# Column halves, a second queue and another order of loads at the two seams of a transformer kernel

## The chip, the cores and the metric

The kernel runs on one core of a Trainium2 chip. The metric is the time of one execution on the device, in microseconds (us); for several runs it is their median.

## What is computed

The input x has 16 sequences of 512 tokens with 256 channels, in float32. First comes a block of attention with 16 heads of 16 channels whose softmax runs over the heads (axis 1), with a residual and a layer norm. Then come two layers of local attention (8 heads of 64 channels, windows of 128 tokens) and a gated MLP, with a residual and a layer norm at the end.

```
# first block
q = (x @ Wq.T + bq), k = ..., v = ...              # 16 heads of 16
scores = einsum("bqnd,bknd->bnqk", q, k) / sqrt(16)
attn = softmax(scores, axis=1)                     # over the heads
x = layernorm(x + (attn @ v) @ Wo.T + bo)
# two layers
for l in range(2):
    h = shift_token(x);  q, k, v = split(h @ wqkv[l], 3)
    q, k = rotary_xpos(l2norm(q) * q_scale[l], l2norm(k) * k_scale[l])
    x = x + local_attention(q, k, v) @ wo[l]
    h = layernorm(shift_token(x)) * ln_g + ln_b
    a, g = split(h @ w1[l] + b1[l], 2)
    x = x + (a * gelu(g)) @ w2[l] + b2[l]
out = layernorm(x_before_layers + x)
```

## The kernel before

The program has two stages, each a block in which every engine has its own list of instructions; a block ends when all engines, and the DMAs it waits for, are done. `head_attention` does the first block of attention, `layers` does both layers. Semaphores order the engines; each engine works through its list in the order in which it is written, and so does each queue of DMAs. SP issues all DMAs. The change touches the start of each stage, its seam.

**The start of the heads.** Per sequence the heads make xT (x transposed on PE), project it into q and k in two halves of 128 channels each (`ot` 0 and 1), and split q and k into three bf16 parts that add up to the float32 value (`parts`, named a_parts in the trace; ACT writes a part at L310, PE subtracts it at L477). The scores need the parts side by side on other partitions, so that one bf16 matmul of 128 rows adds the eight products that matter (`TERMS`). This is the packing: `pack` (L198 to L203) copies with 8 DMAs one half `ot` of q or k from 128 partitions to tiles `qk8` (a_q, a_k), each DMA to 16 partitions, 128 KB. A sequence is packed with 4 times 8 DMAs. The attention then runs over 16 units per sequence, a query tile of 128 times a key tile of 128 (unit u has query tile u // 4, key tile u % 4): PE makes the scores of 16 heads (L513), DVE takes the largest (L399), PE subtracts it (L523), ACT makes the exponentials (L352). The scores of unit u + 1 are issued in unit u. For all sequences but the first, projection and packing run in the units of the sequence before; for the first they stand alone. Ahead of the first packing SP issues the loads of the first layer's weights (`start_layer_loads`, `load_raw`: w_o, w_w, raw_weights, 2.8 MB in all) and of the second sequence's x. PE waits ahead of the first scores for all 32 packing DMAs (L506 to L508).

**The start of the layers.** SP issues 5 loads of the second layer's small weights, the rotary tables (b_base_tab), 8 rows of scales, and then the first sequence's x (L902 to L912). ACT rounds the projection weights raw_weights to fp32r in one instruction (`split_high`, L1116), DVE subtracts what was rounded from what was read (`split_low`, L1261): a high and a low part, three column blocks of 512 for q, k and v. POOL sets tiles to constants and cuts the masks; ACT, DVE and PE wait for all 14 of these instructions. PE transposes the first tile of x (L1412), ACT evacuates it (L1051 to L1055), DVE makes its low part (L1267 to L1270), PE projects q, k and v (L1434), ACT squares q and k (L1083, L1085), DVE multiplies the tables with the scales (L1280, both layers, 8 instructions) and then q and k with the tables (`rot_products`, L1216 to L1224), POOL makes the norms, DVE scales k (`scale_k`, L1228), and PE transposes q and k (L1528, L1532).

## Time and profile before

| | |
|---|---|
| three runs | 4290.41, 4290.5, 4295.36 us; median 4290.5 |
| the profiled execution | 4285.34 us, its span 4283.6 |
| PE, DVE, ACT, POOL busy | 93%, 73%, 67%, 51% of the span |
| stage of the heads | 0 to 1468 us of the span |
| stage of the layers | 1468 us to the end |

All times in the rows below are microseconds from the start of the span of the profiled execution. A row of the timeline reads: start, length, engine, line, operation, tile written <- tiles read, shape, how many instructions the row merges, and in brackets how long the engine stood idle before it and what ended that. "SPq" is SP issuing DMAs; its rows tell when they were issued, not when they landed.

### The profile page before, as it was taken

The page shows a single profiled execution, that of the slowest core. Times are in us where ns is not written, and L with a number is a line of the kernel's source. Part 1 is how long each engine was busy: PE and PEld are TensorE (multiplying, and loading weights), DVE is VectorE, ACT ScalarE, POOL GpSimd, SP SyncE. Part 2 cuts the span into 40 slices and gives each one's busy share as a digit, 9 for nine tenths or more (in the row PEclk, how much of TensorE's full clock was granted, in tenths as well). Part 3 has the DMA queues.
Part 4 walks back from the last instruction along what each step waited for, and adds up shares of the span by engine and source line. Part 5 has one row for each costly group of instructions (what it writes and reads, how often), then busy time and mean ns, then how long its engine had stood idle before and what let it go on. Part 6 is the DMA issues. An engine that isn't in the chain of part 4 may idle for free.

```text
span 4283.6 us, 95669 instructions
## 1 busy us (share of the span) xinstructions
PE 3974.8 (93%) x36004; PEld 3284.9 (77%) x36064; DVE 3120.1 (73%) x7348; ACT 2876.3 (67%) x7337; POOL 2199.3 (51%) x2168
## 2 busy tenths in 40 slices
PE   6999999999999679999999999999999999999997
PEld 4777777777777568888888888877878788888876
DVE  4999999999999666666666666666666766666665
ACT  3666666666666467676767676766676767676665
POOL 4999999999999623333333333333333333333332
PEclk9999999999999899999999999999999999999999
DMA  5543445444543100000000000000000000000000
GB/s 109 71 69 63 68 69 77 63 64 71 72 65 52 49 29 14 14 17 19 17 14 17 19 17 14 17 32 17 22 19 29 19 24 19 29 19 24 19 24 25
DMA packets 175104, 159.25 MB, mean 37 GB/s; under 512 B 22194, under 2 KB 173620, under 8 KB 174644
## 3 DMA queue, kind: packets, MB, share of 16 engines
q1 hardware_dynamic: 174644, 153.13, 19.1%
q8 instruction: 287, 4.70, 0.5%
q14 instruction: 173, 1.42, 0.1%
HBM read 52.40 MB, written 25.17 MB: 18 GB/s over the span
## 4 chain that ended last, share of the span: by engine, by line
PE 16%; issue 16%; ACT 15%; DVE 14%; POOL 5%; SPq 0%; POOLq 0%; DMA 0%; DVEq 0%; ACTq 0%
PE b_X L1434 4%; PE b_S L1454 3%; DVE b_S L1246 3%; PE b_M L1556 3%; ACT b_p L1194 3%; ACT b_hn L1077 2%; ACT L1162 2%; PE b_M L1547 2%; DVE b_ss L1220 2%; DVE b_qT L1235 2%; ACT b_g L1162 2%; DVE b_kT L1235 2%; POOL b_rstd L1035 1%; PE b_F L1582 1%; PE b_S L1464 1%
## 5 line engine op out<-in xcount | busy, mean ns | idle before, releaser
L352 ACT ACTIVATE a_p<-a_S 128x512 f32<-128x512 f32 x1024 | 528.8, 604 | 266.8 <-PE a_S L523 266.8
L399 DVE TENSOR_REDUCE a_half_max<-a_S 128x128 f32<-128x1024 f32 x512 | 603.0, 1219 | 139.0 <-PE a_S L513 133.1
L252 POOL TENSOR_TENSOR a_z<-a_p 128x1024 f32<-128x1024 f32 x256 | 604.0, 2359 | 148.6 <-ACT a_p L352 148.6
L1194 ACT ACTIVATE b_p<-b_S,b_nb 128x256 f32<-128x256 f32 (+1 forms) x1024 | 443.8, 445 | 329.2 <-DVE b_nb L1246 329.2
L1434 PE MATMUL b_X<-b_wqkv,b_hT 128*128 128x512 f32 x2304 | 649.2, 417 | 1.3 <-DVE b_hT L1270 1.3
L1503 PE MATMUL b_F<-b_hnT,b_w 128*128 128x256 f32 (+1 forms) x4224 | 584.6, 287 | 5.6 <-issue 5.6
L1503 PEld LDWEIGHTS b_F<-b_hnT,b_w 128*128 128x128 f32 (+1 forms) x4224 | 532.8, 187 | 18.4 <-issue 5.9
L1434 PEld LDWEIGHTS b_X<-b_wqkv,b_hT 128*128 128x128 f32 x2304 | 417.3, 190 | 100.2 <-issue 21.8
L971 POOL TENSOR_TENSOR b_t<-b_t 128x512 f32<-128x512 f32 x128 | 165.1, 1290 | 627.0 <-DVE b_t L1218 627.0
L416 DVE TENSOR_TENSOR a_p<-a_p,a_O 128x1536 f32<-128x1536 f32 x256 | 446.1, 1743 | 3.1 <-ACT a_O L326 3.1
L1255 DVE TENSOR_SCALAR b_a<-b_F,w_b 128x256 f32<-128x256 f32 (+1 forms) x384 | 183.4, 477 | 346.0 <-ACT b_g L1105 346.0
L1582 PE MATMUL b_F<-w_w,b_a 128*128 128x256 f32 x1536 | 362.3, 386 | 70.0 <-DVE b_a L873 68.5
L1246 DVE CUSTOM_DVE_ANT_0 b_S<-b_S,b_mask,b_rn 128x256 f32<-128x256 f32 (+1 forms) x1024 | 400.1, 452 | 1.2 <-PE b_S L1454 1.2
L1582 PEld LDWEIGHTS b_F<-w_w,b_a 128*128 128x128 f32 x1536 | 283.5, 191 | 118.4 <-DVE b_a L873 82.0
L1200 ACT ACTIVATE b_PT<-b_S 128x1024 f32<-128x1024 f32 (+1 forms) x256 | 235.3, 919 | 188.0 <-PE b_S L1464 188.0
L513 PE MATMUL a_S<-a_q,a_k 128*128 128x128 bf16 x4096 | 334.5, 221 | 16.4 <-DMA a_k<-a_parts 15.7
L1035 POOL TENSOR_TENSOR b_rstd<-b_ve,c_half 128x1 f32<-128x1 f32 x128 | 69.7, 545 | 543.8 <-DVE b_ve L1347 543.8
L523 PE MATMUL a_S<-a_nm,c_identr 128*128 128x512 f32 x1024 | 310.2, 425 | 37.6 <-DVE a_nm L403 35.6
L255 POOL TENSOR_TENSOR a_z<-a_z 128x512 f32<-128x512 f32 x256 | 330.9, 1293 | 20.1
L260 POOL TENSOR_TENSOR a_p<-a_p,a_zi 128x512 f32<-128x512 f32 x256 | 327.1, 1278 | 1.3 <-ACT a_zi L320 1.3
L555 PE MATMUL a_YZ<-a_z,c_ident 128*128 128x128 f32 x2048 | 324.7, 281 | 0.5 <-DVE a_r L412 0.5
L523 PEld LDWEIGHTS a_S<-a_nm,c_identr 128*128 128x128 f32 x1024 | 175.7, 188 | 185.5 <-DVE a_nm L403 157.7
(153 smaller groups left out, 8601.3 us busy)
## 6 DMA issues: line engine op xcount, KB each, us to landing
a_q<-a_parts SPq DMA_DIRECT2D x256, 128.0 KB, 5.1
a_k<-a_parts SPq DMA_DIRECT2D x256, 128.0 KB, 5.0
a_x<-in_x SPq DMA_DIRECT2D x16, 512.0 KB, 4.0
a_xr<-in_x SPq DMA_DIRECT2D x64, 128.0 KB, 5.1
x_after_heads<-a_n SPq DMA_DIRECT2D x64, 128.0 KB, 5.0
b_x<-x_after_heads SPq DMA_DIRECT2D x16, 512.0 KB, 4.1
x_after_layer<-b_xo SPq DMA_DIRECT2D x32, 256.0 KB, 2.3
b_x<-x_after_layer SPq DMA_DIRECT2D x16, 512.0 KB, 4.2
```

What stands on the lines that cost most here:

```text
L252: nc.gpsimd.tensor_tensor(z8[:], e[:, 0:8], e[:, 8:16], ALU.add).then_inc(s_zt, 1)
L255: nc.gpsimd.tensor_tensor(z4[u % 4][:], z8[:, 0:4], z8[:, 4:8], ALU.add).then_inc(s_zt, 1)
L352: nc.scalar.activation(probs[u % NE][:, hs], S[:, hs], ACT.Exp, scale=HDIM ** -0.5).then_inc(s_exp, 1)
L399: nc.vector.tensor_reduce(out=half_max[:, half], in_=S[:, 8 * half:8 * half + 8].rearrange("p h q -> p q h"), axis=AX.X, op=ALU.max, negat ...
L416: nc.vector.tensor_tensor(e, e, ZI.unsqueeze(1).to_broadcast([P, DVE_HEADS, P]), ALU.mult).then_inc(s_p, 1)
L513: last = nc.tensor.matmul(S[:, h], k8[:, h % JH, h // JH, kt * P:(kt + 1) * P], q8[:, h % JH, h // JH, qt * P:(qt + 1) * P], start=(h % 4 ...
L523: nc.tensor.matmul(S[:, 4 * b:4 * b + 4], identr[:], negmax[u % 2][:].unsqueeze(1).to_broadcast([P, 4, P]), start=False, stop=True, skip_g ...
L1194: last = nc.scalar.activation(probs[hf][:, i, keys(w_)], SB[:, i, keys(w_)], ACT.Exp, bias=nb[hf][:, i:i + 1], scale=-1.0, accum_out=rs[w_ ...
L1246: last = nc.vector.tensor_tensor_reduce(out=SB[:, i, cols], in0=SB[:, i, cols], in1=hidden_keys, scale=rn[w_ % 2][:, h:h + 1], scalar=LARG ...
L1434: last = nc.tensor.matmul(X[i][:], hT_of(k, a), wqkv[:, b, k, i * INNER:(i + 1) * INNER], start=(k == 0 and (a, b) == PART_PAIRS[0]), stop ...
L1503: last = nc.tensor.matmul(F[i % 2][0:size, part], w1[:, a, k, col:col + size], hnT[:, b, k, hf * 2 * P:(hf + 1) * 2 * P], start=(k == 0 an ...
L1582: last = nc.tensor.matmul(F[1][:, t], a_sb[h][:, c, t * P:(t + 1) * P], W[layer(-d)]["w2"][:, c], start=(c == 0), stop=(c == CHUNKS - 1))
```

## The change

At the first seam, x of the second sequence is asked for first, then come the packing DMAs, then the weights. The packing of the first sequence is made in column halves (256 of 512 columns, `FIRST` and `REST`): q's first half with 8 DMAs of both `ot` (128 KB), k's first half with 8 DMAs of 64 KB on SP for `ot` 0 and 8 on ACT's queue for `ot` 1, then k's and q's second halves with 8 DMAs of 128 KB each. The first scores wait for the first halves, unit 2 for the rest of k, unit 8 for the rest of q. ACT waits for the rest before it overwrites `parts` with the second sequence's.

At the second seam, x is asked for first, then tables and scales, then the second layer's weights. The split of the projection weights is made in three column blocks, on ACT and on DVE; the third block's low part comes after the low part of xT. PE, ACT and DVE wait for 3 constants instead of 14 at the start, and for the weights and the rest of the constants later. The tables of the second layer are made after `rot_products` of the first tile; the scale rows (srow) lie in another tile (b_oU), which is free till later.

```
         sp.wait_ge(s_bo, 5)
...
+        sp.wait_ge(s_pt, CT)
+        load_x(1)
+        sp.wait_ge(s_part, part_count(0, 1, 2))
+        first_pack(sp, 0, slice(0, CT), FIRST, s_first)
+        sp.wait_ge(s_part, part_count(0, 2, 2))
+        first_pack(sp, 1, slice(0, 1), FIRST, s_first)
+        sp.wait_ge(s_part, part_count(0, 3, 2))
+        first_pack(sp, 1, slice(0, CT), REST, s_rest)
+        first_pack(sp, 0, slice(0, CT), REST, s_rest)
         if W0 is not None:
             start_layer_loads(sp, W0, w, 0, s_w0)
             load_raw(sp, raw, w, 0, s_w0)
-        sp.wait_ge(s_pt, CT)
-        load_x(1)
-        for i in range(4):
-            pack(0, 0, i)
...
+    def first_pack(engine, which, ots, cols, signal):
+
+        for t, (of_k, of_q) in enumerate(TERMS):
+            part = of_k if which else of_q
+            engine.dma_start(qk8[0][which][16 * t:16 * t + 16, :, ots, cols], parts[which][:, part, ots, cols]
+                             ).then_inc(signal[which], 16)
...
                 act.wait_ge(s_pt, 8 * n + 3 + i)
+                if n == 1:
+                    act.wait_ge(s_rest[which], PACKED_REST)
...
+        act.wait_ge(s_part, part_count(0, 3, 2))
+        first_pack(act, 1, slice(1, CT), FIRST, s_first)
         act.wait_ge(s_pz, 3)
...
+                for which in range(2) if n == 0 else []:
+                    pe.wait_ge(s_first[which], PACKED_FIRST[which])
+            if n == 0 and b == 0 and u in (TILES // 2, UNITS // 2):
+                pe.wait_ge(s_rest[1 if u == TILES // 2 else 0], PACKED_REST)
...
-        split_high(0)
-        act.wait_ge(s_w, WEIGHTS)
-        act.wait_ge(s_c, 14)
+        src, high, _ = split_weights(0)
+        for i, signal in enumerate((s_first_high, s_first_high, s_high)):
+            cols = slice(i * INNER, (i + 1) * INNER)
+            nc.scalar.activation(high[:, :, cols], src[:, :, cols], ACT.Copy).then_inc(signal, 1)
+        act.wait_ge(s_c, READY)
...
-        pe.wait_ge(s_w, WEIGHTS)
-        pe.wait_ge(s_c, 14)
+        pe.wait_ge(s_c, READY)
         tile_parity["next"] = 0
         transpose_h(-1, -1, 3, 1)
         projection_ready(0, 0)
+        pe.wait_ge(s_first_split, 1)
         project(0, s_q)
+        pe.wait_ge(s_first_split, 2)
         project(1, s_k)
+        pe.wait_ge(s_split, 1)
         project(2, s_v)
+        pe.wait_ge(s_w, WEIGHTS)
```

What SP issues at the first seam, after the rows of biases (a_x is the second sequence's x). Before:

```order
L697 DMA w_o<-in_wo 128x4x256
L697 DMA w_w<-in_w 128x6x256
L697 DMA w_b<-in_b 128x12
L697 DMA w_g<-in_ln_g 128x2
L697 DMA w_b<-in_ln_b 128x2
L691 DMA raw_weights<-in_wqkv 128x2x1536
L188 DMA a_x<-in_x 128x4x256 [waits a_proj_psum]
L202 DMA a_q<-a_parts 16x8x512 [waits a_part]
```

And with the change:

```order
L201 DMA a_x<-in_x 128x4x256 [waits a_proj_psum]
L192 DMA a_q<-a_parts 16x16x256 [waits a_part]
L192 DMA a_q<-a_parts 16x16x256 x7
L192 DMA a_k<-a_parts 16x8x256 [waits a_part]
L192 DMA a_k<-a_parts 16x8x256 x7
L192 DMA a_k<-a_parts 16x16x256 [waits a_part]
L192 DMA a_k<-a_parts 16x16x256 x7
L192 DMA a_q<-a_parts 16x16x256 x8
L723 DMA w_o<-in_wo 128x4x256
```

The 2.8 MB of weights moved from ahead of the packing to behind it, and each packing DMA copies rows of 256 columns instead of 512. (ACT issues 8 more of the form a_k<-a_parts 16x8x256, between its last a_parts and its first a_v.)

What DVE does at the second seam, from its first instruction there (b_t and b_X are q and k before rotation and the projections in PSUM). Before:

```order
L1261 TENSOR_TENSOR b_wqkv<-raw_weights,b_wqkv 128x3072 [waits b_weights_high,b_constants]
L1267 TENSOR_TENSOR b_hT<-b_X,b_hT 128x128 [waits b_hT_evacuated]
L1268 TENSOR_TENSOR b_hT<-b_X,b_hT 128x128
L1270 TENSOR_TENSOR b_hT<-b_X,b_hT 128x1
L1280 TENSOR_TENSOR b_tab<-b_base_tab,b_t 128x256 [waits b_weights]
L1280 TENSOR_TENSOR b_tab<-b_base_tab,b_t 128x256 x3
L1280 TENSOR_TENSOR b_base_tab<-b_base_tab,b_t 128x256 [waits b_tables]
L1280 TENSOR_TENSOR b_base_tab<-b_base_tab,b_t 128x256 x3
L1216 TENSOR_TENSOR b_t<-b_X,b_tab 128x512 [waits b_squares,b_tables]
```

And with the change:

```order
L1320 TENSOR_TENSOR b_wqkv<-raw_weights,b_wqkv 128x2x512 [waits b_first_weights_high] x2
L1300 TENSOR_TENSOR b_hT<-b_X,b_hT 128x128 [waits b_hT_evacuated,b_constants]
L1301 TENSOR_TENSOR b_hT<-b_X,b_hT 128x128
L1303 TENSOR_TENSOR b_hT<-b_X,b_hT 128x1
L1320 TENSOR_TENSOR b_wqkv<-raw_weights,b_wqkv 128x2x512 [waits b_weights_high]
L1310 TENSOR_TENSOR b_tab<-b_base_tab,b_oU 128x256 [waits b_tables_and_scales_loaded]
L1310 TENSOR_TENSOR b_tab<-b_base_tab,b_oU 128x256 x3
L1249 TENSOR_TENSOR b_t<-b_X,b_tab 128x512 [waits b_squares,b_tables]
```

The split moved apart around the low part of xT, and the second layer's tables (b_base_tab written) went from ahead of the first rotation to behind its last instruction, ahead of the scaling of k.

## Rows read from the trace of the kernel before

**Rows 1.** The page: busy time, share of the span and instructions of each engine.

```profile
PE 3974.8 (93%) x36004; PEld 3284.9 (77%) x36064; DVE 3120.1 (73%) x7348; ACT 2876.3 (67%) x7337; POOL 2199.3 (51%) x2168
```

**Rows 2.** Stretches of the first seam: PE, PEld, DVE, ACT, POOL, PEclk, DMA share, GB/s.

```profile
38.00:43.00 5.00, 0.01 (x1) 0.00 (x0) 0.00 (x0) 0.66 (x2) 0.00 (x0) 1.00 1.15 151
43.00:53.70 10.70, 0.00 (x0) 0.01 (x1) 0.00 (x0) 0.00 (x0) 0.00 (x0) 0.50 0.96 125
53.70:63.50 9.80, 7.38 (x44) 6.02 (x44) 5.44 (x6) 2.06 (x4) 2.86 (x2) 0.50 0.01 2
```

**Rows 3.** Timeline of the first seam.

```profile
20.73 10.52 SPq L202 DMA_DIRECT2D a_q<-a_parts  x16
...
25.45 0.69 ACT L310 ACTIVATE a_parts<-a_B,a_bq 128x512 bf16<-128x512 f32 x1 [0.48 <-PE a_B L477]
...
31.29 10.31 SPq L202 DMA_DIRECT2D a_k<-a_parts  x16
...
33.56 0.69 ACT L310 ACTIVATE a_parts<-a_B,a_bk 128x512 bf16<-128x512 f32 x1 [0.48 <-PE a_B L477]
...
53.72 1.86 PE L513 MATMUL a_S<-a_q,a_k 128*128 128x128 bf16 x16 [15.71 <-DMA a_k<-a_parts]
...
65.65 1.86 PE L513 MATMUL a_S<-a_q,a_k 128*128 128x128 bf16 x16
...
78.20 0.67 ACT L310 ACTIVATE a_parts<-a_B,a_bq 128x512 bf16<-128x512 f32 x1
```

**Rows 4.** DMA of 26 to 50 us, when only packing was moved.

```profile
DMA packets 3996, 3.64 MB, mean 152 GB/s; under 512 B 443, under 2 KB 3996, under 8 KB 3996
```

**Rows 5.** The tile a_q in 1042 to 1068 us: its DMAs from issue to landing.

```profile
DMA to landing us min/median/max: 3.3/4.8/6.0
```

**Rows 6.** DMA of 2023.1 to 2023.9 us (b_hs, rows of 512 B): packets, MB, share.

```profile
q1 hardware_dynamic: 128, 0.06, 28.3%
```

**Rows 7.** DMA of 2025.4 to 2028.2 us (b_x, rows of 1 KB): packets, MB, share.

```profile
q1 hardware_dynamic: 522, 0.52, 61.0%
```

**Rows 8.** Timeline of the second seam.

```profile
1468.26 0.38 SPq L697 DMA_DIRECT2D w_o<-in_wo  x1
1468.27 2.76 ACT L1116 ACTIVATE b_wqkv<-raw_weights 128x3072 fp32r<-128x3072 f32 x1 [2.21 <-PEq L1614]
...
1473.76 3.36 DVE L1261 TENSOR_TENSOR b_wqkv<-raw_weights,b_wqkv 128x3072 fp32r<-128x3072 f32 x1 [8.33 <-POOL b_mask L1005]
...
1475.30 0.43 SPq L899 DMA_DIRECT2D b_x<-x_after_heads  x1
...
1480.00 0.66 PE L1412 MATMUL b_X<-c_ident,b_x 128*128 128x128 f32 x2 [16.78 <-DMA b_x<-x_after_heads]
...
1481.79 1.42 DVE L1280 TENSOR_TENSOR b_tab<-b_base_tab,b_t 128x256 f32<-128x256 f32 x4
...
1481.93 6.74 PE L1434 MATMUL b_X<-b_wqkv,b_hT 128*128 128x512 f32 x18 [1.27 <-DVE b_hT L1270]
...
1485.60 0.69 DVE L1216 TENSOR_TENSOR b_t<-b_X,b_tab 128x512 f32<-128x512 f32 x1 [0.91 <-ACT b_sq L1083]
...
1490.44 0.21 DVE L1224 TENSOR_SCALAR b_ssc<-b_ss 128x16 f32<-128x16 f32 x1
...
1492.38 0.69 DVE L1228 TENSOR_TENSOR b_t<-b_t,b_rn 128x512 f32<-128x512 f32 x1 [1.72 <-POOL b_rn L990]
```

**Rows 9.** DMA issues of 1468 to 1480.5 us: KB each, median us to landing.

```profile
w_w<-in_w SPq DMA_DIRECT2D x1, 768.0 KB, 5.8
b_base_tab<-in_tab SPq DMA_DIRECT2D x1, 512.0 KB, 5.2
b_x<-x_after_heads SPq DMA_DIRECT2D x1, 512.0 KB, 4.6
b_t<-in_q_scale SPq DMA_DIRECT2D x2, 32.0 KB, 4.3
```

**Rows 10.** The page: issues of b_x over the whole span.

```profile
b_x<-x_after_heads SPq DMA_DIRECT2D x16, 512.0 KB, 4.1
```

More of the change, by code:

```diff
@@ L114, in head_attention @@
     s_pack = [[sem(f"packed_{n}{i}") for n in "qk"] for i in range(2)]
+    s_first = [sem(f"first_packed_{n}") for n in "qk"]
+    s_rest = [sem(f"rest_packed_{n}") for n in "qk"]
     s_S = sem("scores")
@@ L506, in scores_bank @@
             if u == 0 and b == 0:
-                for of in s_pack[par]:
-                    pe.wait_ge(of, PACKED * (r + 1))
+                for of in s_pack[par] if n else []:
+                    pe.wait_ge(of, PACKED * (r + par))
+                for which in range(2) if n == 0 else []:
+                    pe.wait_ge(s_first[which], PACKED_FIRST[which])
+            if n == 0 and b == 0 and u in (TILES // 2, UNITS // 2):
+                pe.wait_ge(s_rest[1 if u == TILES // 2 else 0], PACKED_REST)
             qt, kt = u // TILES, u % TILES
@@ L746, in layers @@
     t2 = [sb(f"t2{i}", [P, LHEADS, LDIM]) for i in range(2)]
-    srow = [t2[0][:, 4 * i:4 * i + 4] for i in range(LAYERS)]
     ss = sb("ss", [P, 2 * LHEADS])
@@ L761, in layers @@
     oU = sb("oU", [P, IH, P])
+    srow = [oU[:, 2 * i:2 * i + 2].rearrange("p a (b d) -> p (a b) d", d=LDIM) for i in range(LAYERS)]
     oT = sb("oT", [P, IH, P])
@@ L784, in layers @@
     s_tab = sem("tables")
+    s_scales = sem("tables_and_scales_loaded")
+    s_first_high, s_first_split = sem("first_weights_high"), sem("first_weights_split")
     s_x = [sem(f"x_loaded{i}") for i in range(2)]
@@ L837, in layers @@
     s_stored = [sem(f"stored{i}") for i in range(2)]
-    WEIGHTS = 16 * (LAYER_LOADS + 1 + 8)
+    WEIGHTS, SCALES = 16 * LAYER_LOADS, 16 * (1 + 8)
+    READY, MASKS, FILLED = 3, 11, 14
     block = ctx.enter_context(nc.Block())
@@ L900, in load_x @@
                          ).then_inc(s_x[par], 16)
[L902 to L904 removed]
+        load_x(0, 0, 0, 0)
+        sp.dma_start(base_tab[:], w["tab"].rearrange("(t p) k d -> p t k d", p=P)).then_inc(s_scales, 16)
         for layer in range(LAYERS):
@@ L907, in _ @@
                 row = w[name][layer]
-                sp.dma_start(srow[layer][:, 2 * i], row.partition_broadcast(P)).then_inc(s_w, 16)
+                sp.dma_start(srow[layer][:, 2 * i], row.partition_broadcast(P)).then_inc(s_scales, 16)
                 swapped = w[name + "_swapped"][layer]
-                sp.dma_start(srow[layer][:, 2 * i + 1], swapped.partition_broadcast(P)).then_inc(s_w, 16)
-        load_x(0, 0, 0, 0)
+                sp.dma_start(srow[layer][:, 2 * i + 1], swapped.partition_broadcast(P)).then_inc(s_scales, 16)
+        start_layer_loads(sp, W[1], w, 1, s_w)
         def one(n, par, r, layer):
@@ L992, in _ @@
         nc.gpsimd.memset(zero_col[:], 0.0).then_inc(s_c, 1)
+        for i in range(2):
+            nc.gpsimd.memset(hT1[i][:].bitcast(F32), 0.0).then_inc(s_c, 1)
         nc.gpsimd.memset(three_halves[:], 1.5).then_inc(s_c, 1)
@@ L1006, in _ @@
                                     base=0, pattern=[[1, P]], channel_multiplier=-1).then_inc(s_c, 1)
+        for i in range(2):
+            nc.gpsimd.memset(a_sb[i][:], 1.0).then_inc(s_c, 1)
+        nc.gpsimd.memset(hs[:], 0.0).then_inc(s_c, 1)
         rotate(0)
@@ L1125, in _ @@
         evacuate_v(0, 0)
+        act.wait_ge(s_w, WEIGHTS)
         def one(n, par, r, layer):
@@ L1271, in low_hT, with tables @@
                                     ).then_inc(s_hTl, 1)
-        dve.wait_ge(s_c, 14)
-        split_low(0)
-        low_hT(-1, 3)
-        dve.wait_ge(s_w, WEIGHTS)
-        for layer in range(LAYERS):
+        def tables(layer):
             need(dve, s_tab, TILES * layer)
@@ L1280, in _ @@
                 nc.vector.tensor_tensor(tab[layer][:, t], base_tab[:, t], srow[layer], ALU.mult).then_inc(s_tab, 1)
+        src, high, low = split_weights(0)
+        for i, (ready, signal) in enumerate(((s_first_high, s_first_split), (s_first_high, s_first_split),
+                                             (s_high, s_split))):
+            if i == 2:
+                dve.wait_ge(s_c, READY)
+                low_hT(-1, 3)
+            cols = slice(i * INNER, (i + 1) * INNER)
+            dve.wait_ge(ready, min(i + 1, 2) if i < 2 else 1)
+            nc.vector.tensor_tensor(low[:, :, cols], src[:, :, cols], high[:, :, cols], ALU.subtract).then_inc(signal, 1)
+        dve.wait_ge(s_scales, SCALES)
+        tables(0)
+        dve.wait_ge(s_tab, TILES)
+        rot_products(0, 0, 0)
+        tables(1)
         dve.wait_ge(s_tab, LAYERS * TILES)
-        rot_products(0, 0, 0)
         scale_k(0, 0)
+        dve.wait_ge(s_w, WEIGHTS)
+        dve.wait_ge(s_c, FILLED)
         def one(n, par, r, layer):
@@ L1425, in projection_ready @@
             pe.wait_ge(s_hTl, t + 1)
-            if isinstance(t, int) and t % (TILES * SEQS) == 0:
+            if isinstance(t, int) and t > 0 and t % (TILES * SEQS) == 0:
                 pe.wait_ge(s_split, SPLITS.index(("wqkv", layer)) + 1)
```

11 lines of the change are left out of this document (4 added, 7 removed).

## Prediction

> **What bounds the kernel now.** I read the busy shares first: PE works 93% of the span [rows 1], so the long middles of both stages are PE's, and a change that leaves their instructions alone can only win where PE stands still. The stretches of 10 us then show two places where it does, and the change is at both. For each I read the timeline, where the bracket of PE's row names what ended the wait.
>
> At the first seam PE has no work from 38 to 53.7 us, and only the DMA engines are busy, at 151 GB/s [rows 2]. PE's first scores waited 15.7 us for a_k, the packing [rows 3]. SP had issued the last of the 32 packing DMAs at 41.6, so it is not the issue that was late but the transfers: 32 of 128 KB at 152 GB/s [rows 4] are 32 x 0.862 = 27.6 us. They came behind the weights, which SP had issued ahead of them.
>
> At the second seam PE's first transposes waited for x, 16.8 us [rows 8]. SP asked for x at 1475.30, 7.0 us after its first load of the stage at 1468.26. The weights were ready by then: ACT's rounding ended at 1471.0, DVE's difference at 1477.1, having waited for POOL's masks until 1473.8. So x ended the wait last, by 2.9 us.
>
> What both seams cost is paid once: what follows is the same list of instructions on each engine, and moves as a whole.
>
> **First seam, what it is worth.** The first half that PE now waits for is half of the bytes: 8 DMAs of 128 KB (q), 16 of 64 KB (k). The first is issued when the sixth part is written, 25.45 + 0.69 = 26.1 us [rows 3], into an idle queue, since the weights come behind now. From an idle queue a packing DMA took 3.3 us to land [rows 5]: 29.4. After that the engines' pace counts. Whole rows of 1 KB go at 0.862 us per 128 KB. Rows of 512 B are new for the packing, so I bound them. In b_hs, which also copies rows of 512 B from SBUF to SBUF, a packet took 28.3% x 16 x 0.8 us / 128 = 28 ns [rows 6]; in b_x a packet of 1 KB took 61.0% x 16 x 2.8 / 522 = 52 ns [rows 7]. So a half row costs 0.54 of a whole one, and 128 KB of half rows 1.09 x 0.862 = 0.94 us. At the least they cost the bytes alone (0.862), at the most as much as a whole row each (1.72). I take 0.94, since the nearest row is one of that very row length. Seven more DMAs of q: 29.4 + 6.6 = 36.0. The 16 of k: 8 x 0.94 = 7.5, 43.5. From 36.5 on SP issues the rest behind them, and its transfers share the engines with ACT's last ones: half of one, 0.5, so 44.0, and PE starts at 44.1 instead of 53.7. **Gain 9.6 us.**
>
> Issuing doesn't bind this, by little: SP's 16 DMAs at 0.65 us each (10.52 / 16 [rows 3]) end at 36.5; ACT's 8 begin at 34.25, when the twelfth part is written. A DMA issued by ACT is not in the trace; SP's nearest rows give 0.65 each, so the last is issued at 38.8 and lands by the 3.3 of an idle queue at 42.1, ahead of 44.0. At nothing per issue, the engines still need until 44; at 1 us each ACT's last lands at 44.6, 0.6 later.
>
> What the new waits cost:
> - ACT's evacuations of v stand behind its 8 DMAs, after 34.25 + 8 x 0.65 = 39.5. Who needs v comes after the first scores at 44. Nothing.
> - PE waits in unit 1 for the rest of k. Those scores stood at 65.65, now 56.1. The rest of k is another 8 x 0.94: 51.5. Cover 4.6 us.
> - The rest of q lands by 59. PE needs it in unit 7; ACT needs it ahead of the part of the second sequence that stood at 78.20, now 68.6 [rows 3]. Cover 9 us. Behind ACT's wait stand its exponentials, so it would cost the pace if it came.
> - The weights come behind all that, 2.8 MB, and are needed a whole stage later. The next x and the rows for the residual queue behind them for some 8 us; they are needed by the next sequence and after the fourth unit. Nothing.
>
> The granted clock was 0.5 (1.2 GHz) from 43 to 63.5; PE had been idle since 38, and had worked again for 9.8 us when it rose [rows 2]. With PE idle from 38 to 44 I count on the same fall and the same climb, so on no gain. If the clock stays up, the stretch in which PE worked at half the clock is shorter by up to some 1.5 us, an estimate from its first two units, 11.9 us [rows 3].
>
> **Second seam, what it is worth.** x is asked for at 1468.26. Its loads landed after 4.1 us (median) [rows 10], 4.6 here [rows 9], and the nearest other load of its size after 5.2 at worst. I take 4.3, plus 0.13 to PE: PE starts at 1472.7 instead of 1480.0. **Gain 7.3 us**, between 6.5 and 7.6. What is late next:
> - The split. ACT's three blocks are 2.76 us of work cut in three: the first done at 1469.3, the last at 1471.2. DVE's blocks are 3.36 / 3 = 1.1 us each, no longer behind the masks: two are done by 1471.6. The low part of xT is due at 1.3 us after PE's start, 1474.0: cover 2.3 us. The third block then ends at 1475.8, needed for v after the projections of q and k, at half clock some 4.5 us after 1474.6: cover 3 us.
> - Tables and scales. SP issued 14 DMAs from 1468.26 to 1475.30 [rows 8], 0.50 us each. The last of the 8 rows is now the tenth, 1472.8; with 4.3 [rows 9] it lands at 1477.1; four tables cost 1.42 [rows 8]: 1478.5. The rotation stood at 1485.60, less 7.3 is 1478.3. That is 0.2 late at face value; but the rows no longer wait behind weights, so I put it at nothing.
> - The second layer's tables (1.42) now stand between b_ssc and b_t by b_rn, where DVE was idle 1.72 us [rows 8]. Cover 0.3.
> - The weights of the second layer are issued last; w_w, the twelfth, at 1473.8, and took 5.8 [rows 9]: 1479.6, the rest by 1480. PE now waits for them after the projections, at 1474.6 + 6.7 = 1481.3. Cover 1.3.
>
> **Sum.** 9.6 + 7.3 = 16.9. The profiled execution took 4285.3 us (span 4283.6 and 1.7 around it), so 4268.4; the median of the three runs was 4290.5, 5.2 above it, and with the same difference I say **4273.6**. A half row at 0.5 to 0.65 of a whole one gives 10.8 to 6.9 at the first seam, and the second 7.6 to 6.5, so the forecast's own range is 4272 to 4277; the three runs differed by 5 among themselves.
>
> **Rivals.**
> - *Half rows cost as much as whole ones.* The packing is slow: 0.862 us x 16 / 128 = 108 ns of an engine for a packet of 1 KB, where b_x takes 52. If that goes by the packet and not by its bytes, the first scores come at 29.4 + 30 x 0.862 + 0.6 = 55.9, 2.2 later than before, and the rest of k lands 13.8 after the first halves, at 69.1, while unit 1 wants it at 67.8. The first seam loses 3.5, the second gives 7.3: 4286.7. For it: no row shows packing with half rows. Against: between b_hs and b_x the time of a packet goes nearly by its bytes. A half row at 0.8 of a whole one gives 4280.
> - *Two queues run side by side.* If ACT's queue gets engines that SP's would have left idle, or half rows run at the pace of loads, issuing is the bound: 42.1 less what a small DMA lands sooner, about 41.4; 12.2 + 7.3, 4271.0. The Trainium skill, "DMA: Bandwidth & Descriptors", "Issuing engines are not separate DMA queues", says that DMAs of all issuing engines run on the same 16 DMA engines and only the issue time is saved; by that this rival falls. No run here shows two queues yet. The same page, "Specifications", gives 512 B as the least size at full rate and 435 GB/s as the ceiling; by those the 2 MB of the first half would be an estimated 4.8 us and this rival would hold. The packing's 152 GB/s [rows 4] is far from it, and the measurement decides.
> - *Slower: the two queues hinder each other.* ACT's and SP's half rows go to 16 partitions each, at the same time. The place is the wait for the first halves and, behind it, that for the rest of k; the price hangs on that of a half row, r whole ones. The first scores come at 30 + 25.9 r; from r = 0.87 unit 1 waits for the rest of k, which lands at 29.4 + 39.7 r against 65.65 before. That eats the second seam's 7.3 at r = 1.10, is slower by 0.2% from r = 1.31, and gives 4306 at r = 1.5. For it: a packet of the packing already takes twice what one of a load takes. Against: half a row would have to cost more than a whole.
>
> **How the numbers follow.** Forecast 0.74; half rows as whole ones, with the cases between, 0.14; side by side 0.08; hindered 0.04. 0.2% is 8.6 us, about what a measurement of this kernel can tell from no change; faster by that means below 4281.9. Forecast and side by side lie there, and a quarter of the first rival: 0.86. Within: 0.10. Slower: 0.04. The range goes from 4267 (side by side, less the runs' spread) to 4284 (between the forecast and the first rival).
>
> **What would show it.** PE's first scores between 43 and 45.5, their wait about 6 us; packing at about 140 GB/s until then; no wait for the rest in unit 1; PE's first transposes of the layers 4.4 us after that stage's first issue, the projection at once after them, the first rotation 10 us after that stage begins. Wrong it is if the first scores come after 48, if the rotation waits for the tables, or if the middles change their pace.

## The result and the profile after

The changed kernel takes 4280.4 us, the median of 7 runs (4275.9 to 4286.5); the kernel before took 4293.1 in 7 runs beside them (4290.4 to 4295.6). The ratio of the two is 0.997, with a 95% interval from 0.9961 to 0.998: 12.7 us less, between 8.6 and 16.7. The predicted time was 4273.6 with a gain of 16.9. The sign is right and the size nearly; of the gain a quarter is missing, and nearly all of that at one seam.

The profiled execution took 4280.4 us, its span 4278.3. The busy time of the engines is that of [rows 1] to within 5.1 us, and PE's instructions are as many: nothing was saved but waiting.

```profile
PE 3979.9 (93%) x36004; PEld 3288.0 (77%) x36064; DVE 3121.0 (73%) x7350; ACT 2879.8 (67%) x7339; POOL 2204.3 (52%) x2168
```

**First seam.** The timeline of after, the rows that answer to [rows 3]. A row is: start, length, engine, line, operation, tiles, and in brackets the idle time before it and what ended it.

```profile
26.27 5.32 SPq L192 DMA_DIRECT2D a_q<-a_parts  x8
...
31.64 10.98 SPq L192 DMA_DIRECT2D a_k<-a_parts  x16
...
34.38 5.32 ACTq L192 DMA_DIRECT2D a_k<-a_parts  x8
...
49.96 1.86 PE L539 MATMUL a_S<-a_q,a_k 128*128 128x128 bf16 x16 [11.85 <-DMA a_k<-a_parts]
...
53.82 2.08 PE L549 MATMUL a_S<-a_nm,c_identr 128*128 128x512 f32 x4 [2.00 <-DVE a_nm L425]
...
60.69 2.08 PE L549 MATMUL a_S<-a_nm,c_identr 128*128 128x512 f32 x4 [2.58 <-DVE a_nm L425]
...
67.62 1.19 PE L549 MATMUL a_S<-a_nm,c_identr 128*128 128x512 f32 x4 [0.86 <-DVE a_nm L425]
```

The issues come where they were predicted, from 26.3 on, but PE's first scores come at 49.96, not 44.1. They waited 11.85 us, and still for the packing of k. Before they came at 53.72 [rows 3], so the gain is 3.8 us instead of 9.6. The last three rows are the steps of the first three units (L549 subtracts the largest score). The third starts at 67.62; in the kernel before it is this one:

```profile
69.76 1.19 PE L523 MATMUL a_S<-a_nm,c_identr 128*128 128x512 f32 x4 [0.47 <-DVE a_nm L403]
```

So 2.1 us are left of the 3.8 by the third unit. Where they went is in the stretches of after (start and end, length, then busy time of PE, PEld, DVE, ACT, POOL; then the granted clock, the share of the DMA engines, GB/s), to be held against [rows 2]:

```profile
43.00:49.90 6.90, 0.00 (x0) 0.00 (x0) 0.00 (x0) 0.00 (x0) 0.00 (x0) 0.50 1.28 133
49.90:56.70 6.80, 4.75 (x30) 3.79 (x31) 2.65 (x3) 2.05 (x4) 0.00 (x0) 0.50 1.27 104
56.70:60.10 3.40, 1.42 (x17) 1.18 (x15) 3.16 (x3) 0.02 (x1) 3.22 (x2) 1.00 1.27 107
60.10:66.90 6.80, 5.86 (x22) 3.33 (x22) 3.62 (x4) 3.04 (x6) 3.48 (x3) 0.50 1.18 190
```

The granted clock fell to 0.50 (1.2 GHz) at 43.0 as before, rose at 56.7, and fell once more from 60.1 to 66.9. Before, it rose at 63.5 and stayed up. So the second unit of after again takes 6.9 us (60.69 to 67.62) where before it took 5.3 (64.46 to 69.76). In these two executions the start was earlier, and one more unit was paid at half the clock.

That second fall does not hang on the change alone, as two of the kernels below show. The one with the second layer's weights behind tables and scales has the first seam of after, and there the clock rose at 58.0 and stayed up (first row). The one with the second seam alone has the first seam of before, and there it fell twice more, from 66.0 (second row) and from 72.8:

```profile
58.00:64.00 6.00, 3.86 (x22) 1.89 (x22) 3.71 (x4) 3.05 (x6) 3.05 (x2) 1.00 1.14 233
```

```profile
66.00:69.40 3.40, 3.02 (x15) 2.31 (x16) 0.33 (x1) 2.19 (x5) 0.18 (x1) 0.50 0.47 164
```

The first scores vary as well: before's seam gave them at 53.72 and 55.65, after's at 49.96, 48.19 and 54.19. What the first seam is worth in the end is therefore read from the medians below.

**Second seam.** The timeline of after, answering to [rows 8]:

```profile
1467.03 2.95 ACT L1151 ACTIVATE b_wqkv<-raw_weights 128x1024 fp32r<-128x1024 f32 x3 [2.20 <-PEq L1663]
...
1471.01 0.66 PE L1458 MATMUL b_X<-c_ident,b_x 128*128 128x128 f32 x2 [9.03 <-POOL b_mask L1030]
...
1472.99 6.10 PE L1480 MATMUL b_X<-b_wqkv,b_hT 128*128 128x512 f32 x18 [1.31 <-DVE b_hT L1303]
...
1476.13 1.43 DVE L1310 TENSOR_TENSOR b_tab<-b_base_tab,b_oU 128x256 f32<-128x256 f32 x4 [2.06 <-DMA b_oU<-in_k_scale_swapped]
1477.59 0.69 DVE L1249 TENSOR_TENSOR b_t<-b_X,b_tab 128x512 f32<-128x512 f32 x1
...
1480.91 0.66 PE L1577 MATMUL b_X<-c_ident,b_t 128*128 128x128 f32 x4 [1.82 <-DMA w_b<-in_ln_b]
...
1483.72 0.69 DVE L1261 TENSOR_TENSOR b_t<-b_t,b_rn 128x512 f32<-128x512 f32 x1 [0.78 <-POOL b_rn L1018]
...
1486.99 0.91 PE L1500 MATMUL b_S<-b_kT,b_qT 64*128 64x128 f32 x6 [0.98 <-DVE b_kT L1268]
```

Counted from each kernel's first load of this stage, PE's transposes come after 4.0 us instead of 11.7: 7.7 earlier (predicted 7.3). What ended their wait was x: the bracket names POOL's mask, but PE waits there for 3 constants and x alone, and x is the one that came then: it landed at 1470.88. From the transposes to the first scores of the layers it is 16.0 us; before it was 15.2, to this row:

```profile
1495.19 1.55 PE L1454 MATMUL b_S<-b_kT,b_qT 64*128 64x128 f32 x12 [1.09 <-DVE b_kT L1235]
```

So the seam gave 7.0 in these two executions. Of the 0.8 lost on the way, 0.3 lies ahead of DVE's scaling of k (12.7 us after the transposes, before 12.4), and the rest in PE's transposes of k behind it, which ran at half the clock here (1.12 us instead of 0.66).

Other traces of the same two seams spread widely. From the stage's first load to the first scores of the layers it is 26.9 us in before and 30.0 in the kernel with the first seam alone, whose layers are before's (x took 7.5 us to land there). It is 20.0 us in after, and 20.9 to 22.4 in seven other kernels below with after's layers. So by single traces the seam gives 4.5 to 10.0, and after's is the quickest of its eight. The difference among these eight arises at the last row of scales: it took 4.7 us to land in after, and DVE stood 2.06 for it, but 6.0 to 7.1 us in the seven others, where DVE stood 2.8 to 4.5. The second-seam kernel and the kernel in which the rest waits:

```profile
1483.80 1.43 DVE L1284 TENSOR_TENSOR b_tab<-b_base_tab,b_oU 128x256 f32<-128x256 f32 x4 [2.84 <-DMA b_oU<-in_k_scale_swapped]
```

```profile
1470.82 1.43 DVE L1311 TENSOR_TENSOR b_tab<-b_base_tab,b_oU 128x256 f32<-128x256 f32 x4 [4.45 <-DMA b_oU<-in_k_scale_swapped]
```

From the first scores on the lead of after over before shrinks slowly: it is 8.2 us there, 7.6 at ACT's squares that stood at 1501.6 before, 6.9 at 1600, 6.4 at 4265 and 5.3 at the end. Both kernels scatter by some 5 to 10 us from run to run, and the profiled execution of before lies below all seven of its runs (4285.3, against medians of 4290.5 and 4293.1); the gain is to be read from the medians.

### The profile page after: what moved, and what is told of

Same layout as the page of the kernel before. It is cut to its first block, busy times and chain, and to the rows that moved or that the text cites. A ratio compares the mean times of both kernels' runs of the same rounds, so it can differ in the third digit from the quotient of the medians.

```text
span 4278.3 us, 95691 instructions
## 1 busy us (share of the span) xinstructions
PE 3979.9 (93%) x36004; PEld 3288.0 (77%) x36064; DVE 3121.0 (73%) x7350; ACT 2879.8 (67%) x7339; POOL 2204.3 (52%) x2168
## 4 chain that ended last, share of the span: by engine, by line
PE 16%; issue 16%; ACT 15%; DVE 14%; POOL 5%; POOLq 0%; DMA 0%; SPq 0%; DVEq 0%; ACTq 0%
PE b_X L1480 4%; PE b_S L1500 3%; DVE b_S L1279 3%; PE b_M L1605 3%; ACT b_p L1227 3%; ACT b_hn L1107 2%; ACT L1195 2%; PE b_M L1596 2%; DVE b_ss L1253 2%; DVE b_qT L1268 2%; ACT b_g L1195 2%; DVE b_kT L1268 2%; POOL b_rstd L1065 1%; PE b_F L1631 1%; PE b_S L1510 1%
## 5 line engine op out<-in xcount | busy, mean ns | idle before, releaser
L1549 PEld LDWEIGHTS b_F<-b_hnT,b_w 128*128 128x128 f32 (+1 forms) x4224 | 533.0, 187 | 18.3 <-issue 5.9
L549 PE MATMUL a_S<-a_nm,c_identr 128*128 128x512 f32 x1024 | 310.8, 425 | 39.4 <-DVE a_nm L425 37.3
L549 PEld LDWEIGHTS a_S<-a_nm,c_identr 128*128 128x128 f32 x1024 | 175.9, 189 | 188.2 <-DVE a_nm L425 160.3
```

What stands on the lines that cost most here:

```text
L549: nc.tensor.matmul(S[:, 4 * b:4 * b + 4], identr[:], negmax[u % 2][:].unsqueeze(1).to_broadcast([P, 4, P]), start=False, stop=True, skip_g ...
L1549: last = nc.tensor.matmul(F[i % 2][0:size, part], w1[:, a, k, col:col + size], hnT[:, b, k, hf * 2 * P:(hf + 1) * 2 * P], start=(k == 0 an ...
```

## The experiments

Each kernel is the changed one with the edit shown, or the one before with one half of the change. Where one time is given, it is one execution; a kernel before beside them took 4294.1 (a load ahead, PE kept busy, the second layer's weights) and 4290.7 (the other four).

**Whole rows.** The weights still behind, but whole rows by SP alone.

```
-        first_pack(sp, 0, slice(0, CT), FIRST, s_first)
...
-        first_pack(sp, 0, slice(0, CT), REST, s_rest)
+        for i in range(4):
+            pack(0, 0, i)
```

> The changed kernel, but the first packing is made of whole rows of 1 KB again, all by SP, in 32 DMAs as before; x first and weights last stay. Theory A (half rows cost far more than half a row, so the halves bring little and it was the weights' place that counted): the first DMA lands at 20.7 + 3.3 = 24.0, 31 more at 0.862 us: first scores at 50.8, less than 1 us behind the changed kernel's 49.96. Rival B (half rows cost about half, and the second queue or the rest spoils it): the same 50.8 here, but then the two runs without second queue or rest in the way must come to 44 to 45.

It took 4287.2 us. PE's first scores came 7 us after what both theories wanted:

```profile
57.86 1.86 PE L526 MATMUL a_S<-a_q,a_k 128*128 128x128 bf16 x16 [17.59 <-DMA a_k<-a_parts]
```

Both had taken the pace of [rows 4], 0.862 us per 128 KB. The DMA of 30 to 34 us, when only whole rows of the packing were moved, first in before and then in this kernel:

```profile
DMA packets 661, 0.60 MB, mean 151 GB/s; under 512 B 72, under 2 KB 661, under 8 KB 661
```

```profile
DMA packets 541, 0.49 MB, mean 123 GB/s; under 512 B 61, under 2 KB 541, under 8 KB 541
```

The same copies, issued in the same way, run at 151 GB/s behind the 2.8 MB of weights and at 123 GB/s (1.07 us per 128 KB) in a queue that was empty. One program scatters here too: the kernel with the second seam alone, which has before's first seam, shows 143 GB/s in this stretch. In the trace the 16 completions of one DMA are spread over its whole time in before (in this stretch none comes more than 0.2 us after the last), while here they come close together, in bursts of about 0.4 us a microsecond apart. After moves half rows in this stretch, at 105 GB/s:

```profile
DMA packets 873, 0.42 MB, mean 105 GB/s; under 512 B 54, under 2 KB 873, under 8 KB 873
```

105 to 123 makes a half row 0.59 of a whole one. The forecast's 0.54 was near, the whole row it was multiplied with was not. And moving the weights behind the packing does not help the packing at all by itself: the first scores are later than before.

**A load ahead of it.** To test whether a load in front brings the quick pace back, the 1.5 MB of raw_weights go right ahead of those whole rows.

```
+        sp.wait_ge(s_part, part_count(0, 0, 2))
+        load_raw(sp, raw, w, 0, s_w0)
         for i in range(4):
             pack(0, 0, i)
```

> As the kernel with whole rows, but one of the weights' loads (raw_weights, 1.5 MB) is issued at 20.8 us, right ahead of the first packing DMA. Theory A (the packing's 0.865 us per 128 KB before came from the loads ahead of it, which leave the 16 DMA engines at different points of the queue, so that they don't all write into the same 16 partitions at a time; in an idle queue they go in step, at 1.08): 0.865 us again, the engines' completions of one DMA spread over all of it; load 3.6 us, first landing near 26, first scores at 53 to 54, earlier than the 57.9 with nothing ahead, though 1.5 MB more are moved. Rival B (something else made the packing slower, the place of buffers or the stage of the other engines): 1.08, first scores at 59.5 to 61.

First scores at 60.53, 4297.7 us; in 30 to 34 us:

```profile
DMA packets 576, 0.52 MB, mean 131 GB/s; under 512 B 64, under 2 KB 576, under 8 KB 576
```

The first scores lie in rival B's range. The pace of 131 GB/s lies between 123 and 151, no further from 123 than 143 is from 151 in two executions of before's seam, and the longest pause between completions also lies between: 0.2 us in before, 0.3 at 143, 0.4 here and 0.7 in the kernel with nothing ahead. One load ahead does not restore the pace. What exactly in before's queue makes 143 to 151 stays open; that the packing's pace depends on more than its own form is shown.

**The rest waits.** SP issues the second halves only when the first halves of k have landed.

```
         sp.wait_ge(s_part, part_count(0, 3, 2))
+        sp.wait_ge(s_first[1], PACKED_FIRST[1])
         first_pack(sp, 1, slice(0, CT), REST, s_rest)
```

> The changed kernel, but SP issues the second halves (the rest) only when the first halves of k have landed. Theory A: q still lands at 38.5, 1.2 us per DMA of 128 KB; k then at 0.49 us per 64 KB: first scores at 46.4, since 3.5 us of the 49.96 were the rest's share of the engines. The rest of k lands about 58.4, just as unit 1 wants it. Rival B (the two queues slow each other, the rest does nothing): first scores still at 49 to 50.

4273.1 us. The first issue and the first scores:

```profile
24.66 5.34 SPq L192 DMA_DIRECT2D a_q<-a_parts  x8
...
43.26 1.86 PE L540 MATMUL a_S<-a_q,a_k 128*128 128x128 bf16 x16 [6.75 <-DMA a_k<-a_parts]
```

The opening was 1.6 us quicker here (see the last section), so I count from the first issue: 18.6 us to the first scores, against 23.7 in after (26.27 to 49.96). Of these 5.1 us the first halves' own pace gives 1.5 by the landings in the trace (the first DMA of q 0.2 sooner, 7 more at 1.13 instead of 1.22 us, 16 of k at 0.44 instead of 0.49); the other 3.6 the second halves had cost. How they did is in after's DMA of 44 to 49.4 us, by queue (packets, MB, share of the engines; q1 is SP's, q10 ACT's):

```profile
q1 hardware_dynamic: 1037, 0.51, 88.6%
q10 hardware_dynamic: 474, 0.21, 38.9%
```

ACT's queue had 0.21 MB left of what PE waited for, 1.6 us at the 133 GB/s that the stretches above show. It took over 5 us, since SP's queue had gone on to the second halves, whose DMAs are twice as large, and the engines served both in turn.

The wait has a price behind it: the rest of k landed only at 55.7, and PE's scores of the third unit, at 55.76, waited 0.56 us for it.

**One queue.** All of k's first half on SP, ahead of the rest.

```
-        first_pack(act, 1, slice(1, CT), FIRST, s_first)
...
         sp.wait_ge(s_part, part_count(0, 3, 2))
+        first_pack(sp, 1, slice(1, CT), FIRST, s_first)
         first_pack(sp, 1, slice(0, CT), REST, s_rest)
```

> The changed kernel, but k's first halves of the second 128 channels are issued by SP, behind those of the first, ahead of the rest; ACT issues nothing. Theory A (the queue of an engine adds nothing, order is what counts): k lands at 0.49 us per 64 KB behind q's 38.5: first scores at 46.4. Rival B (a second queue lets the DMA engines do more at a time; 0.49 us per 64 KB came from it, q's 0.61 is the pace of one queue): 38.5 + 16 x 0.61 = 48.2, first scores at 48.3. What the change was meant for (issuing from two queues saves time): later than 49.96.

4274.9 us; first issue, first scores, and then the DMA of 40 to 44 us, and that of after from 39 to 43, where two queues carried the same DMAs of 64 KB:

```profile
26.11 5.33 SPq L192 DMA_DIRECT2D a_q<-a_parts  x8
...
46.92 1.86 PE L538 MATMUL a_S<-a_q,a_k 128*128 128x128 bf16 x16 [8.97 <-DMA a_k<-a_parts]
```

```profile
DMA packets 1187, 0.54 MB, mean 135 GB/s; under 512 B 131, under 2 KB 1187, under 8 KB 1187
```

```profile
DMA packets 1170, 0.54 MB, mean 134 GB/s; under 512 B 126, under 2 KB 1170, under 8 KB 1170
```

One queue moves as much as two, and the first scores come 20.8 us after the first issue instead of 23.7. The second queue was a loss of 2.9 us: it gave no rate and let the second halves overtake. The Trainium skill, "DMA: Bandwidth & Descriptors", "Issuing engines are not separate DMA queues", says that DMAs of all issuing engines run on the same 16 engines and interleave; 134 against 135 GB/s agrees. The interleaving is what cost here, by the two kernels without it.

**q as soon as it is written.** The rest waits, and q's half goes in 16 DMAs of 64 KB, `ot` 0 without waiting for `ot` 1.

```
+        for ot in range(CT):
+            sp.wait_ge(s_part, part_count(0, ot, 2))
+            first_pack(sp, 0, slice(ot, ot + 1), FIRST, s_first)
```

> As the kernel in which the rest waits, but q's first halves go in 16 DMAs of 64 KB, the first 8 as soon as the first 128 channels of q are written (20.7 us) and not only when all of q is (26.3): in the changed kernel the DMA engines stand idle from 17.5 to 27.5. Theory A: q's halves land at 24.0 to 28.3 and 29.4 to 33.7, k's from 34 on at 0.49 us or by ACT's issue, 34.4 + 8 x 0.66 + 3.3: first scores at 42 to 43.5. Rival B (two queues slow each other): 45 or later.

4273.6 us, first scores at 42.15 after a wait of 4.28, as theory A expected. But the fourth unit's subtraction came at 65.75, 9.3 us ahead of before's, not 11.6: the three units up to it took 6.9, 6.6 and 6.6 us, each partly at half the clock.

**Keep PE busy.** The kernel above with 8 idle matmuls between v's projection and the first scores.

```
+        for i in range(8):
+            nc.tensor.matmul(S[:, 0:4], ident[:], xT[:, 0].rearrange(...), start=True, stop=True, ...)
         for b in range(4):
             scores_bank(0, 0, 0, 0, b)
```

> As the kernel with q by channels, and 8 matmuls of 128x512 f32 (no use, into the scores' banks) between the projection of v and the first scores, to keep PE busy from 38 to 42 us. Theory A (the first units take 6.6 to 6.9 us instead of 5.3 because PE's clock falls to 0.5 after its idle time): granted clock 1.0 through the first units, 5.3 us between the first four subtractions of the maximum instead of 6.9, 6.6, 6.6; the fourth at 61 to 62 instead of 65.75. Rival B (the first units are slow for another reason, or the clock falls anyway): 65 to 66.

4271.8 us. Timeline and stretches:

```profile
37.91 7.03 PE L602 MATMUL a_S<-a_xT,c_ident 128*128 128x512 f32 x16
44.78 1.06 PE L541 MATMUL a_S<-a_q,a_k 128*128 128x128 bf16 x16
```

```profile
43.00:50.00 7.00, 4.50 (x30) 2.53 (x29) 2.65 (x3) 1.22 (x3) 0.00 (x0) 1.00 1.13 124
50.00:55.30 5.30, 4.94 (x31) 3.58 (x32) 2.73 (x3) 2.13 (x5) 3.64 (x2) 0.68 1.25 114
```

With PE working through the seam the granted clock stays at 1.00 where it stood at 0.50 in before and after, the scores take 1.06 us instead of 1.86, and the units go at 5.3 us. It fell once, from 49.9 to 53.4 (0.68 in the second row), and the unit in that stretch took 5.2 us all the same. The idle matmuls ran past the landing of k, at 41.9 by the trace, so the first scores lost 2.6 us to them; with 1.7 us gained on the kernel above by the fourth unit (64.06, between the two theories), the clock is worth more than that in these two executions.

**The second layer's weights behind tables and scales**, in the changed kernel; PE, ACT and DVE wait for them only ahead of the second sequence.

```
+        sp.wait_ge(s_scales, SCALES)
         start_layer_loads(sp, W[1], w, 1, s_w)
```

> The changed kernel, but at the second seam SP issues the second layer's weights only when tables and scales have landed, and PE, ACT and DVE wait for them at the second sequence instead of the first. In the changed kernel the last row of scales landed at 4.7 us, 2.3 after the one before it; DVE waited 2.06 us for it and the first rotation came 6.6 us after PE's first transposes. Theory A (those loads, right behind, hold up the last rows): the last row lands within 3.6 us, the rotation 5.6 us after the transposes, PE's transposes of q no longer wait for w_b. Rival B (the rows are slow by themselves): 6.5 us or more.

PE's transposes came at 1468.94; on DVE the tables and the rotation:

```profile
1473.30 1.43 DVE L1312 TENSOR_TENSOR b_tab<-b_base_tab,b_oU 128x256 f32<-128x256 f32 x4 [1.31 <-DMA b_oU<-in_k_scale_swapped]
1474.77 0.69 DVE L1251 TENSOR_TENSOR b_t<-b_X,b_tab 128x512 f32<-128x512 f32 x1
```

The rotation starts 5.8 us after the transposes; in after it is 6.6 (1471.01 to 1477.59), in the seven other kernels with after's layers 7.5 to 9.0, in before 5.6 [rows 8]. The last row of scales landed after 4.2 us here, against 4.7 to 7.1 in those eight: the weights issued behind the rows had held them up. Theory A is right in the main, though it wanted 3.6, and DVE still stood 1.31 us. The first scores follow 15.5 us after the transposes, 0.5 sooner than in after and 0.9 to 2.9 sooner than in the seven others. The whole took 4282.3 us in its one execution, where that can't be seen.

**Each half of the change alone**, timed, with before 4291.5 (21 runs).

> The kernel before with only the change at the first seam (column halves, two queues, x of the second sequence first, weights last); the layers as before. Theory A (the trace of after: 3.8 us at the first scores, of which the 1.2 GHz stretch that now begins ahead of the third unit takes back 1.6): first scores at 50.0, the third unit's subtraction 2 to 2.2 us earlier than before (69.76), the second seam's first rounding of weights 1 to 2 us earlier, and a median 1 to 4 us below before. Theory B (as predicted, and after's single profile was off): first scores at 44, a median 8 to 10 us below.

Median 4288.1 (11 runs), ratio 0.9991 (0.9982 to 1.0): 3.4 us less, with an interval that reaches down to no gain. The profiled execution took 4293.8, the longest of the 11. Its first scores:

```profile
27.10 5.33 SPq L192 DMA_DIRECT2D a_q<-a_parts  x8
...
36.51 5.38 ACTq L192 DMA_DIRECT2D a_k<-a_parts  x8
...
54.19 1.86 PE L539 MATMUL a_S<-a_q,a_k 128*128 128x128 bf16 x16 [13.95 <-DMA a_k<-a_parts]
```

They came later than both theories expected, 27.1 us after the first issue, and 0.5 later than in before, so this trace doesn't show the median's gain. ACT's DMAs stand 9.4 us behind SP's first here, 8.1 in after, and by the landings of the trace 7 of ACT's 8 were still out when SP's queue reached the second halves, against 5 in after; they took 0.7 to 2.0 us each from there, 1.5 on average. It looks like the same loss, larger because PE's opening let ACT issue a microsecond later; no kernel was run to show that by itself.

> The kernel before with only the change of the layers' start. Theory A (the seams add up): first scores at 53.7 as before; from the stage's first load x lands within 4.5 us, PE's transposes 4 us after that load (before 11.7), the projection 2 after them; the first scores of the layers 6.5 to 8 us earlier counted from that load, and a median 6 to 9 us below before, so that the two halves together give the 12.7 of the whole. Theory B (the 1.2 GHz stretches that follow take back what the seam gives): the same start, but a median only 2 to 5 us below.

Median 4284.5 (11 runs), ratio 0.9983 (0.9974 to 0.9992): 7.0 us less. The median and the transposes are theory A's; the transposes come 4.4 us after the stage's first load, at 1473.32. The first scores of the layers come 6.1 us earlier than before counted from it, a little under the 6.5 expected, and the first scores of the heads at 55.65, not at 53.7 as expected, though nothing had changed there:

```profile
1477.77 0.66 PE L1432 MATMUL b_X<-c_ident,b_x 128*128 128x128 f32 x2 [9.49 <-DMA b_x<-x_after_heads]
```

3.4 and 7.0 make 10.4, within the interval of the whole (8.6 to 16.7).

**All that was found**: q as soon as written, the rest waiting, 4 idle matmuls, the second layer's weights late.

> What the runs so far showed to gain, put together: q's half in DMAs of 64 KB as soon as each is written, the rest of the packing only after the first halves have landed, four idle matmuls (half as many as before) between v's projection and the first scores, the second layer's weights loaded behind tables and scales with nobody waiting for them before the second layer. Theory A (the parts add up): first scores 42 to 43, granted clock 1.0 up to the third unit, its subtraction at 56 to 57 (before 69.76), the layers' first scores 20 us earlier than before, and a median 17 to 23 us below. Theory B (the clock falls later whatever is done, and gives half of it back): the same at the first seam, and 10 to 14 us below in the end.

Median 4270.2 (5 runs, 4269.7 to 4272.3), ratio 0.9952 (0.9939 to 0.9964): 21.3 us less than before.

```profile
37.30 3.60 PE L602 MATMUL a_S<-a_xT,c_ident 128*128 128x512 f32 x8
41.35 1.05 PE L541 MATMUL a_S<-a_q,a_k 128*128 128x128 bf16 x16 [0.45 <-DMA a_k<-a_parts]
...
53.97 1.89 PE L541 MATMUL a_S<-a_q,a_k 128*128 128x128 bf16 x16 [2.73 <-DMA a_k<-a_parts]
```

```profile
38.00:45.90 7.90, 5.04 (x27) 2.53 (x25) 2.65 (x3) 1.77 (x6) 0.00 (x0) 1.00 0.65 87
45.90:49.30 3.40, 3.40 (x24) 2.87 (x24) 2.07 (x2) 1.51 (x4) 1.80 (x1) 0.50 1.25 101
...
52.80:59.60 6.80, 5.43 (x22) 3.57 (x23) 2.65 (x3) 1.72 (x4) 3.60 (x2) 0.50 1.24 108
```

The idle matmuls end as k lands, and the clock is at 1.00 for the first unit. It falls afterwards, twice (45.9 to 49.3, 52.8 to 59.6). But the third unit's subtraction, at 57.87 and not by 57, is late first of all for another reason: PE stood 2.73 us ahead of its scores and waited for the rest of k, the last row of the timeline. The wait that keeps the rest behind the first halves has become the next bound, now that the first scores come early. The lead is 11.5 us at the fourth unit and 11.2 at the end of the heads. The layers' first scores lead by 18.3 us (expected 20); in the span 15.5 are left. By its time this is theory A, by its clock and its third unit it is not.

**Busy at both seams**: the same, with idle matmuls at the end of the heads and the start of the layers.

> The same with three idle matmuls at the end of the heads and eight small ones at the start of the layers, up to the landing of x. Theory A (PE's idleness ahead of the layers is what brings the granted clock to 0.5 there): clock 1.0 from the first projection on, which then takes 3.4 us instead of 6.1, the layers' first scores 2 to 4 us earlier from the stage's first load, and a median 2 to 5 us below that of the kernel with idle matmuls at the first seam alone. Theory B (the fall comes later instead, or the idle matmuls stand in the way): within 2 us of it.

Median 4271.8 (5 runs), ratio 0.9954 (0.9942 to 0.9967): no gain, theory B. The stretches of the second seam:

```profile
1454.90:1461.80 6.90, 3.55 (x20) 2.28 (x19) 2.45 (x2) 3.51 (x4) 4.01 (x12) 0.99 0.45 151
1461.80:1468.60 6.80, 5.48 (x13) 4.07 (x14) 3.12 (x9) 1.11 (x4) 3.15 (x4) 0.50 0.27 69
```

The clock was up (0.99) until x had landed, and fell to 0.50 just as the transposes and the projection began. The idle matmuls moved the fall; they didn't remove it. How much of that is due to their number and place was not tried. Nor did the first seam repeat: with the same four idle matmuls PE stood 2.55 us ahead of the first scores here, and the clock fell at 41.9 instead of 45.9.

## Why the prediction was right, and where not

**That both waits are on the path, and that their seconds arrive at the end: right.** The second half alone moved the median by 7.0 and the whole change by 12.7; the first half alone by 3.4, which is not quite clear of nothing (0.9982 to 1.0). The middles kept their pace: 7.6 us of lead after the second seam was still 6.4 some 2,700 us later.

The prediction named three signs of being wrong, and two of them came: the first scores came after 48, and the rotation waited for the tables. That the time still lies within 4267 to 4284 is in part luck. The upper part of that range was kept for dearer half rows (0.8 of a whole one gives 4280). They cost 0.59, and what used the room up was the slower pace of the emptied queue, which the sum had at nothing, and the second halves' share of the engines, which it had at 0.5 us.

**The second seam's 7.3: right for the transposes and by the median**, which gained 7.0. The transposes gained 7.7, since x landed 3.9 us after its issue, not 4.3. The split and its third block were covered as said. What failed is the step at the tables: I took them as ready, because the scales "no longer wait behind weights". They wait with the weights issued behind them. In after the last row took 4.7 us and DVE stood 2.06: the rotation came 1.0 late, and 0.5 of that reached the first scores, by the kernel that loads the weights later. In the seven other kernels with these layers it came 1.9 to 3.4 late, so after's trace, with its 7.0, is the luckiest of the eight. The second layer's tables were not quite covered either: beside them POOL's first two steps of the norms took 0.50 and 0.28 us instead of 0.21 and 0.22, and the scaling of k came 0.4 later after b_ssc than before. The weights, too, ended PE's wait at 1480.91, though by that time the path ran through DVE's scaling of k.

**The first seam's 9.6: the terms were mis-sized**; it was 3.8 at the first scores and 3.4 by the median. The step by step of 44.1 against 49.96:
- *The first DMA, issued at 26.1 and landed at 29.4.* It was issued at 26.27 and landed at 29.94: 0.5 us lost.
- *Seven more halves of q at 0.94 us.* By the landings they took 1.22 each (105 GB/s in the stretch shown): 1.9 us lost. The ratio to a whole row was near; the whole row's pace was read from a queue with loads ahead [rows 4], and the change empties that queue.
- *k at 8 x 0.94.* 134 GB/s is 0.49 per 64 KB for 0.47: 0.3 us for all 16.
- *"Half of one, 0.5"* for the second halves on SP's queue. By the landings, five of ACT's DMAs were still out at 43.8, 2.4 us at 0.49; the last landed at 49.8, so the sharing cost 3.6, and as much by the kernel in which the second halves waited. I priced a delay of one transfer; but each of ACT's DMAs that was still out had to share the engines with one of twice its size.

With 3.1 for the last, these add to 5.8, and 5.9 us were missing. None of the rivals is what happened. Half rows did not cost as much as whole ones (0.59). The two queues did not run side by side (134 and 135 GB/s). The slower rival named the right place, two queues in each other's way, with the wrong pair: not ACT's first half against SP's first half, but against SP's second.

**The clock: right that it falls again, left out that it can fall more than once.** I allowed for a gain of up to 1.5 us and none the other way. In after's trace 1.6 us more went between the second and the third unit, when the clock fell once more at 60.1. But that differs between executions of the same instructions: after's first seam also ran without a second fall, and before's with two.

## What to carry to other kernels

When a transfer is split so that its first part can be used early, what stands behind it must stay behind it: on the same queue, or behind a wait for the first part's landing. On a second queue the later bytes come alongside and take back what the split gave; here a single wait on SP was worth 3.6 us, about as much as the split had brought. The second part has its own date, though: in the last kernels PE stood up to 2.73 us for it. And a transfer's pace, read from a trace, holds for the queue it was read in: ask what the change takes out of that queue. Look at more than one execution before a gain of a few microseconds is put down to a cause; here the same instructions differed by as much.

## What the runs showed of the hardware that I had not expected

- Copies of the same rows from SBUF to SBUF ran at 123 GB/s with nothing queued before them, at 131 behind one load of 1.5 MB, and at 143 and 151 behind 2.8 MB. Two forms with rows of 512 B differ as well: in after 16x16x256 went at 105 GB/s, 16x8x256 at 134.
- Issuing itself can slow down: in after SP's 8 issues from 42.66 on took 11.11 us, 1.4 each, where those from 26.27 on took 0.67. Eight DMAs of 128 KB had just been issued ahead of them, and the first of these landed at 45.55; whether a full queue is the reason was not tried.
- The same matmuls of the opening take 3.75 or 1.88 us for four while the granted clock reads 1.00 in the rows of both. The trace's record of the clock begins only at 18.1 us in the kernel in which the rest waits, at 22.5 in after and at 28.8 in the kernel with the first seam alone. What a row reads ahead of that is no reading, and the slow sets are just those that began ahead of it: the first set alone, the first two, and the first three. In the last case ACT could issue its DMAs only at 36.5 instead of 34.4. The third set, in after and then with the first seam alone:

```profile
25.35 1.88 PE L490 MATMUL a_B<-a_xT,a_wk 128*128 128x512 f32 x4
```

```profile
26.14 3.22 PE L490 MATMUL a_B<-a_xT,a_wk 128*128 128x512 f32 x4
```

A part of the runs' spread of 5 to 10 us begins here, and another in the units behind, where the clock fell once, twice or three times. This is why the experiments above are counted from the first issue or by the length of PE's wait.
